# Selection of the second batch spread over the maxima of the first batch's attention, on 8 cores

## The edit

On ScalarE, the exponentials of the first selection come before the copies of the last two own key tiles. On VectorE, `largest(1)` moves behind `weigh(0)`, `mark(1)` behind the norm of batch 0, and `keep(1)` to `weigh(1)` go in six pieces between the maxima of batch 0. On TensorE the gates of batch 1 go from head 1 to head 6, their product from head 2 to head 7, and the transpose of x3 from head 5 to behind the last `attend`; ScalarE's copies follow.

```diff
@@ -1396,11 +1396,11 @@
                     nc.scalar.activation(v1(1)[0:MSIZE[mc], mc, :, :], bank(OWN_BANK[4 + mc], H1, D1, parts=MSIZE[mc]),
                                          ACT.Identity).then_inc(own_free, 1)
 
+                exponentials(0)
                 for c in range(2, 4):
                     act.wait_ge(own_full, c + 1)
                     nc.scalar.activation(kT1(1, c), bank(OWN_BANK[c], M), ACT.Copy).then_inc(own_free, 1)
                 drain_own_values(0)
-                exponentials(0)
                 drain_own_values(1)
                 drain_own_values(2)
                 exponentials(1)
@@ -1415,13 +1415,12 @@
                         if h + 2 < H1:
                             exponential(b, h + 2)
                         drain_transposed(b, h)
-                        if b + 1 < NB:
-                            if h == 1:
-                                drain(b + 1, "gT", gT[:], bank(7 + b, 2, S))
-                            if h == 6:
-                                drain(b + 1, "x3T", xT[:], bank(7 + b, 2, S))
+                        if b + 1 < NB and h == 6:
+                            drain(b + 1, "gT", gT[:], bank(7 + b, 2, S))
                         if b >= 1 and h == 6:
                             drain(b - 1, "x4T", xT2[:], bank(5 + b, 2, S))
+                    if b + 1 < NB:
+                        drain(b + 1, "x3T", xT[:], bank(7 + b, 2, S))
                 drain(NB - 1, "oT", oT[:], bank(5 + NB, 4, S))
                 drain(NB - 1, "x4T", xT2[:], bank(5 + NB, 2, S))
 
@@ -1563,31 +1562,33 @@
                 largest(0)
                 square_norms(1)
                 mark(0)
-                largest(1)
                 keep(0)
                 softmax(0)
                 cross(0)
                 halve(0, 4, 2, 1)
                 weigh(0)
+                largest(1)
+                after_ffn(0)
+                norm_apply(0, 0, ln3_rstd, xl3_ready)
                 mark(1)
-                after_ffn(0)
-                keep(1)
-                norm_apply(0, 0, ln3_rstd, xl3_ready)
-                softmax(1)
-                cross(1)
-                halve(1, 4)
                 mask_queries(0)
                 dve.wait_ge(late_full, len(LATE))
                 for mo in range(2):
                     nc.vector.tensor_tensor(prod[:, mo, :], bank(3 + mo, D), prod[:, mo, :], ALU.add).then_inc(late_added, 1)
+                maxima(0, 0)
+                keep(1)
+                maxima(0, 1)
+                softmax(1)
+                maxima(0, 2)
+                cross(1)
+                maxima(0, 3)
+                halve(1, 4)
+                maxima(0, 4)
                 halve(1, 2, 1)
-                maxima(0, 0)
                 weigh(1)
-                maxima(0, 1, 2, 3, 4)
+                maxima(0, 5, 6, 7)
                 after_ffn(1)
-                maxima(0, 5)
                 norm_apply(1, 0, ln3_rstd, xl3_ready)
-                maxima(0, 6, 7)
                 weigh_values(0)
                 mask_queries(1)
                 maxima(1, 0, 1, 2, 3, 4)
@@ -1750,13 +1751,13 @@
                             if h == 7:
                                 put_out(b - 1)
                         if b + 1 < NB:
-                            if h == 1:
+                            if h == 6:
                                 put_gates(b + 1)
-                            if h == 2:
+                            if h == 7:
                                 put_ffn(b + 1)
-                            if h == 5:
-                                put_x3(b + 1)
                     attend(b, H1 - 1)
+                    if b + 1 < NB:
+                        put_x3(b + 1)
                 for h in range(H1 - 3, H1):
                     k, n = a3(f"s{h}", NB - 1)
                     pe.wait_ge(a_free[k], n + 1)
```

## The computation

```python
x = x + tanh(g_xattn[0]) * L0_xattn(layernorm(x), ctx)
x = x + tanh(g_ffn[0])   * L0_ffn(layernorm(x))      # product-key selection: "sc", "gT", "y2" below
x = x + tanh(g_xattn[1]) * L1_xattn(layernorm(x), ctx)  # 8 heads: "x3T", "q", "s0".."s7", "oT", "y"
x = x + tanh(g_ffn[1])   * L1_ffn(layernorm(x))      # linear experts, folded into one product: "x4T", "out"

# L0_ffn: q normalised over batch, s0/s1 = cosine scores against 32 keys each
ts0, ti0 = top_k(s0, 4); ts1, ti1 = top_k(s1, 4)
w = softmax(all 16 pair sums); out = sum_k up[idx_k] * gelu(down[idx_k] . x) * w_k

# L1_xattn, 8 heads of 64, 361 context rows
attn = softmax(q k^T / 8); out = (attn v) @ Wo + bo
```

## Where the time went without the edit

| | before |
|---|---|
| time, median of 3 runs | 473.88 us (470.61 to 475.03) |
| profiled execution: its own time | 472.39 us |
| its span, slowest core (the 8 cores) | 470.7 us (465.9 to 470.7) |
| PE, DVE, ACT, POOL busy over the span | 93%, 67%, 45%, 26% |
| DVE busy, 394 to 413, 413 to 423, 423 to 428 us | 17.12 of 19.00, 9.81 of 10.00, 4.33 of 5.00 us |
| DVE busy, 428 to 440, 440 to 459 us | 4.12 of 12.00, 7.72 of 19.00 us |
| PE busy, 428 to 440, 440 to 459 us | 11.11 of 12.00, 17.23 of 19.00 us |
| granted TensorE clock, 413 to 423 us; the other stretches | 0.83; 1.00 |

### Its profile

One profiled execution on the slowest core, in us unless ns is written; L12 is line 12 of the kernel. 1 busy time (PEld: TensorE's weight loads), 2 busy tenths in 40 slices (PEclk: granted clock), 3 DMA queues, 4 the chain that ended last, 5 costly groups with the idle time before them and its releaser, 6 DMA issues. The chain is left out here.

```text
span 470.7 us, 10810 instructions; the slowest of 8 cores (465.9 to 470.7 us)
## 1 busy us (share of the span) xinstructions
PE 436.0 (93%) x4237; PEld 375.8 (80%) x4237; DVE 317.7 (67%) x667; ACT 211.9 (45%) x463; POOL 123.6 (26%) x206
## 2 busy tenths in 40 slices
PE   7879799999999999999999999998988989998896
PEld 7768688889888788888988789886867868786685
DVE  4698187877878778787877888768411336996332
ACT  5424245636365473654636466362542132305440
POOL 5334033423223234231432243320110103411000
PEclk9987899999999999999999999999998997989999
DMA  7258796574856756567595644656320050000000
GB/s 180 84 121 217 156 226 173 126 207 118 203 178 151 186 132 162 163 159 186 130 254 161 171 104 101 192 155 171 114 91 0 1 201 2 0 2 0 1 1 17
DMA packets 47808, 58.83 MB, mean 125 GB/s; under 512 B 8894, under 2 KB 42382, under 8 KB 47758
## 3 DMA queue, kind: packets, MB, share of 16 engines
q1 hardware_dynamic: 46926, 57.51, 46.5%
q10 hardware_dynamic: 832, 0.63, 0.6%
HBM read 30.28 MB, written 0.20 MB: 65 GB/s over the span
## 5 line engine op out<-in xcount | busy, mean ns | idle before, releaser
L701 DVE TENSOR_REDUCE mx<-psum 100x4 f32<-100x1444 f32 (+1 forms) x72 | 106.6, 1489 | 18.3 <-PE psum L908 18.2
L547 ACT ACTIVATE prob<-psum 120x800 f32<-120x800 f32 (+1 forms) x96 | 75.4, 845 | 25.6 <-PE psum L929 25.6
L929 PE MATMUL psum<-qstack,kstack 128*122 128x200 f32 x384 | 56.6, 283 | 2.5 <-ACT prob L547 1.6
L974 PE MATMUL psum<-e 128*128 128x256 f32 x224 | 55.9, 394 | 0.0
L929 PEld LDWEIGHTS psum<-qstack,kstack 128*122 128x122 f32 x384 | 48.5, 186 | 6.7 <-ACT prob L547 5.4
L860 PE MATMUL psum<-wctx,cparts 128*122 128x256 f32 (+1 forms) x255 | 46.1, 313 | 1.3 <-POOL cparts L237 1.2
L974 PEld LDWEIGHTS psum<-e 128*128 128x128 f32 x224 | 41.6, 195 | 7.0 <-issue 2.1
L860 PE MATMUL psum<-cparts,wctx 128*128 128x362 f32 x180 | 40.7, 361 | 1.8 <-DVE klo L675 1.8
L947 PE MATMUL psum<-prob,v 120*32 120x100 f32 (+1 forms) x1536 | 36.8, 250 | 2.7 <-issue 2.7
L860 PEld LDWEIGHTS psum<-wctx,cparts 128*122 128x122 f32 x255 | 36.6, 193 | 2.9 <-POOL cparts L237 1.4
L947 PEld LDWEIGHTS psum<-prob,v 120*32 120x32 f32 (+1 forms) x1536 | 33.0, 109 | 5.3 <-issue 3.4
(11 more groups left out here) (230 smaller groups left out, 758.4 us busy)
## 6 DMA issues: line engine op xcount, KB each, us to landing
kstack<-khi SPq DMA_DIRECT2D x128, 90.5 KB, 3.3
e<-in_w1T SPq DMA_DIRECT2D x16, 512.0 KB, 4.2
e<-in_w SPq DMA_DIRECT2D x16, 512.0 KB, 5.9
qstack<-qhi SPq DMA_DIRECT2D x128, 50.0 KB, 2.0
kstack<-klo SPq DMA_DIRECT2D x64, 90.5 KB, 3.3
ctx<-in_ctxT SPq DMA_DIRECT2D x15, 361.0 KB, 4.1
qstack<-qlo SPq DMA_DIRECT2D x64, 50.0 KB, 2.0
xs<-in_x SPq DMA_DIRECT2D x4, 200.0 KB
```

What stands on the lines that cost most here:

```text
L547: nc.scalar.activation(prob[0:MSIZE[mc], mc, 8 * h:8 * h + 8, :].rearrange("p (g j) s -> p g (j s)", g=2), psum[0:MSIZE[mc], 2 * h:2 * h + ...
L701: nc.vector.reduce_max(mx[:, 8 * c + 2 * q + a:8 * c + 2 * (q + heads):2], psum[0:S, q:q + heads, 0:M], AX.X).then_inc(quad_free, 1)
L929: last = nc.tensor.matmul(bank(2 * h + q // 2, 4 * S, parts=MWIDE)[:, 2 * S * (q % 2):2 * S * (q % 2) + 2 * S], kstack[:, b % 2, h, q, chu ...
L974: last = nc.tensor.matmul(bank(bk, D), e1[:, e % 2, k, 128 * mo:128 * mo + 128], e2[:, e % 2, k, :], start=k == 0, stop=k == 3)
```

## Timing with the edit

Run time went up by 1.2%.

| | before | after |
|---|---|---|
| time, median (4 runs each) | 474.45 us (470.61 to 475.32) | 477.02 us (476.04 to 483.27) |
| ratio after to before, 95% interval | | 1.012 (1.0069 to 1.017) |
| span of the eight cores, profiled | 465.9 to 470.7 us | 471.7 to 481.5 us |
| last stage, first score product to last residual | 72.1 to 72.2 us, all 8 cores | 78.8 to 79.3 us, cores 0, 1, 4 to 7 |
| stage start to masking of batch 0's queries | 26.7 | 23.8 |

The account below looks back on a forecast made before the run. VectorE was to set the last stage's pace until batch 0's masking at 422.90 us, then a chain alternating between TensorE, ScalarE and VectorE. 473.9 plus 3.5 us for batch 1's later queries, rounded down to 477.0 us; range 472.5 to 480.5.

Parts of the forecast that it names:

- The front: Last stage up to the masking of batch 0's queries: 6.5 us of selection leaves VectorE's path, masking only 1.4 us earlier.
- way to a faster kernel: Shorter gates wait keeps the clock up, heads keep pace: front gains some 3 us more, end near 472.5 us; chance 0.08.
- The heads: Batch 0's heads: selection pieces between maxima 0 and 5; attend ends near 440.9 instead of 439.76 us, about 1.2 us lost.
- The queries of batch 1: Product issued near 440.6 us, then norm, root, transpose, copy: queries near 443.5 instead of 439.76 us, about 3.5 us lost.
- Nothing behind that point gets shorter, so the loss reaches the end: From batch 1's queries to the kernel's end: the loss of about 3.5 us carries through in full.

## Looking back

### Why the time rose, and how the prediction fared

The main cause is the late placement of batch 1's gates, expert product and x3 transpose on TensorE: TensorE now waits for the norm of batch 1 in front of batch 1's queries, and on most cores its clock falls to half behind that gap. Put that way in the otherwise unchanged kernel, the late placement alone made the kernel 1.0169 times as long (1.0067 to 1.027), with a last stage of 78.6 to 78.7 us on five of eight cores. Issued earlier, with eight identity products (products with the identity that write a bank nobody reads) in the first heads, the changed kernel took 0.9998 of the time before, on a stage of 72.0 us against 72.15. The last stage is counted on each core from its first product with the keys to its last residual; there the loss of core 5, 79.0 - 72.15 = 6.9 us, adds up:

| part | us | from |
|---|---|---|
| the masking of batch 0's queries comes earlier | -2.95 | 23.80 against 26.75 us after the stage's start |
| heads of batch 0 wait for maxima behind pieces of the selection | +2.8 | masking to batch 1's queries: 19.56 us with earlier products at full clock, 16.78 before |
| late product, norm, root, transpose and copy before batch 1's queries | +2.95 | queries at full clock: 46.30 us with late products, 43.35 with earlier ones |
| half clock in the first heads | +1.3 | queries at 46.3 us with identity products there, 47.6 without |
| half clock behind the gap before the queries | +2.8 | stage 76.2 us with identity products in the gap, 79.0 without |

How the last two rows share their 4.1 us differs from core to core. On core 4 of the same execution the clock stayed at 1.00 in the first heads, its queries started at 46.29 us, and its stage was still 78.84 us: there the half clock behind the gap cost 3.9 us (78.84 - 74.95). So with the gap behind it the half clock in the first heads need add nothing to the stage. With the gap gone it does: products issued earlier and no identity products left three cores at 73.2 to 73.7 us, against 72.0 on the core that kept its clock. What ScalarE's earlier exponentials are worth was not measured apart from VectorE's new order.

**The front, forecast 1.4 us earlier: right in direction, mis-sized.** It was 2.95 us. The forecast took TensorE's queries to end only 0.7 us before VectorE could mask them, from a queries' start on core 5 that lay behind a product of 5.14 us, the second that folds the linear experts (`late_expert`). Four of the eight cores (0, 1, 5 and 7) had that product slow, partly at a granted clock of 0.50; on the other four it took 3.62 us. The kernel before, all instructions of this product and the one ahead of it, on core 0 and then on core 4 (duration ns min/median/max, first and last start), and then core 4's queries and masking from the timelines:

```profile
L1717 PE MATMUL psum<-e x32: 378/379/634, 403.6 to 418.3; 128*128 128x256 f32 x32
```

```profile
L1717 PE MATMUL psum<-e x32: 378/379/379, 399.8 to 412.8; 128*128 128x256 f32 x32
```

```profile
414.18 2.00 PE L1656 MATMUL psum<-xT,wq 128*128 128x100 f32 x16
...
418.21 0.98 DVE L1540 TENSOR_TENSOR qz<-psum,headmask 128x800 f32<-128x800 f32 x1
```

On core 4 no product was slow, its queries started at 22.7 us after the stage's start instead of 24.1, and its masking still came at the same 26.74 us. So VectorE alone held the front, and by 2.0 us (418.21 - 416.18), not 0.7. After the change the queries start at 21.8 us, another 0.95 us earlier (0.6 was forecast, for the gates), and the masking waits 0.98 us for them: 2.0 and 0.95 make the 2.95 us. The forecast's way to a faster kernel had as its condition that the clock stays up in this stretch. It did, at 1.00; what that was worth is in the 2.95 us already, and the clock fell in two later places.

**The heads, forecast to swallow the front's gain and 1.2 us more: right that the gain goes, by a sum that missed the clock.** The forecast made them 2.6 us longer; at full clock they were 2.8 us longer, so what the starved heads cost was sized well. But where the forecast had TensorE at its usual speed, it ran on core 5 at a granted clock of 0.50 between 424 and 428 us, since VectorE's pieces (the cross product alone takes 2.28 us) left it waiting. Two misses met: the heads began 1.5 us earlier than forecast and took 1.3 us longer, and the last `attend` ended 44.6 us after the stage's start where 44.8 was forecast.

**The queries of batch 1, forecast at 443.5 us: the path was right, the instant by two misses that cancel.** That is 47.4 us after the stage's start; measured were 47.6 on core 5. The chain from the expert product over norm, root, transpose and copy was on the path, as forecast. But the product was issued 43.2 us after the stage's start where 44.5 was forecast (440.6 us), and from there to the queries it took 4.4 us where the forecast left 2.9: its own 2.5 us from the product's end to the normed x3 were right, but for the product (0.9 us) and for transpose and copy (1.0 us) it left only 0.4.

**"Nothing behind that point gets shorter, so the loss reaches the end": this step failed.** What is behind that point got longer, by 2.8 us. The 2.11 us in which TensorE waited for the normed x3, and 0.52 us for its copy, were followed by a granted clock of 0.50, the 1.2 GHz level: queries 3.13 us instead of 1.98, four score products 2.73 instead of 1.46. With identity products in that gap the queries took 2.00 us and the stage 76.2 us instead of 79.0. The forecast had the clock only as a way to a faster kernel. So the forecast loss of 3.5 us in the stage was half of what it was, 6.9.

The Trainium skill, "TensorE: Matmul & The Clock Gate", Part 1, says that the clock gate sets one of two levels, 1.2 or 2.4 GHz, by how busy the array has been; the trace agrees, with a granted clock of 0.50 from 424 to 428 us and from 440 to 444 us, behind stretches in which TensorE was busy 2.85 and 1.54 of 4 us, and 1.00 from 432 to 436 us. The cores left out, 2 and 3, show a third value, 0.81, over long stretches. How busy it has to be does not come out of these rows: core 4 of the same execution was busy 2.21 of 4 us from 420 to 424 us and kept 1.00 behind it. The same page's section on oscillation of the gate describes a kernel whose waits leave each next burst of products cold; here that happened at two places, and identity products in them undid it at both.

**The time, forecast 477.0 us, measured 477.02.** That the number agrees is luck: the loss in the stage was twice the forecast one. The ratio of 1.012 (1.0069 to 1.017) stands for 5.7 us and its interval for 3.3 to 8.1, which takes in the stage's 6.9; the medians differ by only 2.6 us. By the medians the change stayed within 1%, to which the forecast gave 0.57; by the ratio it is slower by over 1%, to which it gave 0.35. The stage's start, behind 390 us of unchanged code, lies anywhere from 387 to 396 us over the cores of the kernels run here, and in the two profiles lies about 2 us earlier after the change. What moves it was not looked into.

### What to carry to other kernels

When a producer is pushed later in an engine's list, count the whole chain that hangs on it up to the next thing the engine needs, and ask what the engine does meanwhile: here a chain exposed late cost 2.6 us by itself and up to 4 us more at half clock behind it. If its input is ready earlier (here the gates were ready some 6 us before their transpose was issued), issue it there. And read the clock of a stretch on several cores before a duration from it goes into a sum: here one product took 5.14 us on the core that was read and 3.62 us on four others, and on these the wait behind it was 2.0 us and not 0.7.

### What the runs showed of the hardware

Gaps equal to 0.01 us gave different clocks: with the late products alone the queries behind them took 2.00 us on one core, 2.24 and 2.27 on two and 3.71 on five of the same execution, and the stage 74.7 to 78.7 us. The kernel before has the same in its front: TensorE waits 1.71 to 1.74 us for the gates of batch 0 on all eight cores, and behind it the second product that folds the linear experts is slow on four (5.14 us on cores 0 and 5) and takes 3.62 us on four. So what a short gap costs differs from core to core of one execution, and the metric, the slowest of eight cores, takes the dearest of them. What decides it was not looked into.

Filling a gap that was not the last one did not help the whole kernel: with identity products in the first heads three cores had a stage of 74.95 us and two 79.0. With the products issued earlier as well, which takes the last gap away, all eight stages were within 0.04 us of each other.
